# Positions of a batch behind the next block of scores, in a gated cross-attention and mixture-of-experts block on one core

**Profiler page.** One profiled execution on the slowest core, in us unless ns is written; L12 is line 12 of the kernel. 1 busy time (PEld: TensorE's weight loads), 2 busy tenths in 40 slices (PEclk: granted clock), 3 DMA queues, 4 the chain that ended last, 5 costly groups with the idle time before them and its releaser, 6 DMA issues.

```text
span 293.9 us, 6082 instructions
## 1 busy us (share of the span) xinstructions
PE 237.2 (81%) x2219; PEld 148.9 (51%) x2219; DVE 153.5 (52%) x419; ACT 138.3 (47%) x310; POOL 168.0 (57%) x261
## 2 busy tenths in 40 slices
PE   1678762988989898998989899965979999999800
PEld 0566421455655565555655645533446666666600
DVE  6479691587886687586877812341013333333400
ACT  6257601577775576576767567314023333333100
POOL 3789850177463784666847576774500666555551
PEclk9988997599997798697998979996899999999975
DMA  7131265554554245545010020020155455653220
GB/s 203 39 81 50 64 107 102 91 106 111 106 69 72 35 74 88 94 115 150 23 36 30 12 63 12 20 72 18 40 138 151 122 127 111 122 127 53 21 21 6
DMA packets 28821, 22.65 MB, mean 77 GB/s; under 512 B 4115, under 2 KB 25912, under 8 KB 28792
## 3 DMA queue, kind: packets, MB, share of 16 engines
q1 hardware_dynamic: 21624, 15.74, 24.0%
q0 software_dynamic: 4672, 5.01, 9.3%
q10 hardware_dynamic: 2496, 1.52, 2.6%
HBM read 9.27 MB, written 5.82 MB: 51 GB/s over the span
## 4 chain that ended last, share of the span: by engine, by line
PE 37%; POOL 16%; DMA 14%; issue 13%; ACT 7%; DVE 5%; SPq 3%; ACTq 3%; POOLq 1%; DVEq 0%
PE PS L1123 10%; PE PS L1103 8%; DMA out<-kst 8%; POOL out L659 5%; DMA qst<-mrow 4%; ACT pt L722 3%; POOL places L621 3%; PE PS L1061 2%; PE PS L1086 2%; PE PS L1156 2%; PE PS L1078 2%; PE PS L1081 2%; ACTq L358 1%; DVE mxb L879 1%; PE PS L1209 1%
## 5 line engine op out<-in xcount | busy, mean ns | idle before, releaser
L722 ACT ACTIVATE pt<-PS 128x512 f32<-128x512 f32 x128 | 71.4, 595 | 47.0 <-PE PS L1103 46.6
L1103 PE MATMUL PS<-qst,kst 49*128 49x192 bf16 (+2 forms) x384 | 51.2, 250 | 12.6 <-DMA qst<-mrow 7.3
L659 POOL DMA_INDIRECT out<-kst x24 | 36.4, 1516 | 40.6 <-DMA out<-kst 18.0
L879 DVE TENSOR_REDUCE mxb<-PS 128x2 bf16<-128x640 f32 x64 | 52.2, 816 | 0.0
L1103 PEld LDWEIGHTS PS<-qst,kst 49*128 49x128 bf16 x384 | 31.5, 100 | 37.1 <-ACT pt L722 14.0
L585 POOL TENSOR_SCALAR_AFFINE_SELECT pt<-pt 128x512 f32<-128x512 f32 x32 | 21.4, 670 | 48.7 <-ACT pt L722 48.6
L878 DVE TENSOR_REDUCE mxb<-PS 128x2 bf16<-128x384 f32 x64 | 34.9, 546 | 26.4 <-PE PS L1086 26.0
L1123 PE MATMUL PS<-pt,vp 128*32 128x256 f32 (+2 forms) x768 | 42.6, 343 | 0.3 <-ACT mrow L715 0.2
L994 DVE TENSOR_TENSOR kst<-PS,kst 128x320 f32<-128x320 f32 x32 | 15.7, 492 | 48.6 <-ACT kst L809 48.6
L621 POOL DMA_INDIRECT places<-rows,dest x32 | 32.2, 1006 | 13.3 <-issue 7.1
L1081 PE MATMUL PS<-kst,qst 48*128 48x320 bf16 x128 | 29.2, 322 | 0.0
(11 more groups left out here) (123 smaller groups left out, 378.1 us busy)
## 6 DMA issues: line engine op xcount, KB each, us to landing
kp<-in_w SPq DMA_DIRECT2D x24, 256.0 KB, 2.9
kst<-kp SPq DMA_DIRECT2D x30, 80.0 KB
qst<-qp SPq DMA_DIRECT2D x36, 64.0 KB
places<-blank POOLq DMA_DIRECT2D x8, 162.5 KB, 3.5
kst<-places SPq DMA_DIRECT2D x8, 130.0 KB, 2.4
out<-xs SPq DMA_DIRECT2D x4, 256.0 KB, 2.7
kst<-kp SPq DMA_DIRECT2D x14, 40.0 KB
xs<-in_x SPq DMA_DIRECT2D x2, 256.0 KB, 4.7
```

The source lines that it names most:

```text
L659: nc.gpsimd.indirect_dma_start(out=tokens, out_offset=bass.IndirectOffsetOnAxis(ap=ex[0:n, e, s, D:D + 1].bitcast(u32), axis=0), in_=yr[0: ...
L722: nc.scalar.activation(pt[:, U % 2, h, :], PS[:, 4 + h % 2, :], ACT.Exp, scale=SCALE).then_inc(exp_done, 1)
L879: nc.vector.tensor_reduce(mxb[:, U % 2, 1, :, p], PS[:, a:a + 2, 192:512], axis=AX.X, op=ALU.max).then_inc(max_done, 1)
L1103: c = nc.tensor.matmul(PS[:, 4 + par, c0:c1], keys_of(r, gp)[:, g0 + p, i, k0:k0 + 128], queries_of(r, gp)[:, g0 + p, i, q0:N], start=True ...
```

**Timings so far.**

| what | us |
|---|---|
| median of 3 runs (lowest to highest) | 295.13 (294.75 to 296.93) |
| the profiled execution's own time | 295.71 |
| its span, first to last instruction | 293.9 |
| TensorE busy | 237.2 |
| POOL busy | 168.0 |
| VectorE busy | 153.5 |
| ScalarE busy | 138.3 |

**Reference program.**

```python
dots = einsum('bhid,bhjd->bhij', q, k) * scale            # 16 heads of 8, 64 + 256 keys
dots = where(j_idx > i_idx + mem_len, -inf, dots)
x = x + tanh(g_xattn) * (softmax(dots) @ v @ Wout + bout)
h = layernorm(x)
top_v, top_i = top_k(h @ Wg + bg, 2)
expert_label = one_hot(top_i, 8).sum(axis=1)
seq = cumsum(expert_label, axis=0) * expert_label         # place of a token with its expert
valid = (seq > 0) & (seq <= 320)
y = sum over both experts of softmax(top_v) * expert(h)   # silu(h W1) * (h W2) W3, valid ones
x = x + tanh(g_ffn) * y
```

**Patch.** For batches 0 to 5 the positions and the scatters stand two slots later, the two steps of the destinations one slot later.

```diff
-        AT_POS = 4 * SL + 15
-        AT_DEST = (5 * SL + 1, 5 * SL + 2)
-        AT_SENT = (5 * SL + 4, 5 * SL + 6, 5 * SL + 12, 5 * SL + 20)
+        AT_POS = 5 * SL + 1
+        AT_DEST = (5 * SL + 2, 5 * SL + 3)
+        AT_SENT = (5 * SL + 6, 5 * SL + 8, 5 * SL + 14, 5 * SL + 22)
```

**Predicted.** TensorE's program-order queue was taken as the bound: a 0.82 us wait and 0.67 us of positions ahead of each tick's scores. 3.0 + 1.0 - 0.6 plus 1.1 for the clock gave 4.5 us, so 290.6 us, range 286.0 to 295.6.

**Outcome.** Change in run time: -2.9%.

The changed kernel takes 287.42 us (median of 4 executions, 284.45 to 289.63) against 294.94 us: a ratio of 0.971, 95% interval 0.962 to 0.979. It is 7.5 us faster where 4.5 were forecast. The profiled execution is the shortest of the four, 284.45 us with a span of 281.6; before it was 295.71 and 293.9, so the two traces differ by 11.3 us in time and 12.3 us in span, more than the medians do. Why the executions of the changed kernel lie so far apart is part of the answer.

The account below looks back on a forecast made before the run.

Parts of the forecast that it names:

- TensorE's queue: Batches 0 to 3: scores ahead of positions cover the wait for `xs`; line 1156 could come 1.20 us sooner.
- VectorE takes part back: Line 1156 waits 0.45 us for VectorE's copy of the base, leaving 0.75 us a batch, 3.0 us for four.
- Batch 4: In its tick VectorE has no maxima ahead of the product; the gain is 1.0 us.
- POOL at the end: Batch 6's weights, now ahead of batch 5's fourth scatter, wait for ScalarE's exponentials: a cost of 0.6 us.
- The queue's sum: Whole kernel without the clock: 3.0 + 1.0 - 0.6 = 3.4 us gained.
- The clock: TensorE's half-clock pieces behind the moved positions: one of six fewer, none lasting 6.8 us, 1.1 us gained.
- Case B: Rival: clock stays at 2.4 GHz behind most places; 288.4 us with three pieces gone, 285.1 with six; chance 0.18.
- A: Likeliest case: gain as summed, with zero to two half-clock pieces fewer, 289.5 to 291.7 us; chance 0.40.
- C: Rival: the stall only moves, VectorE is later and line 1156 starts where it did; 294.7 us; chance 0.27.
- D: Rival: slower by the clock, the new wait lengthening falls to 6.8 us; 298.3 us with six extra pieces; chance 0.15.

Follow-up runs that it names:

- e1: The changed kernel measured once more, no edit: 283.95 us, six executions from 280.85 to 288.02, ratio 0.959.
- e2: The kernel before with three filling matmuls of 512 columns in the stall ahead of the positions of batches 0 to 5: 287.78 us, ratio 0.977.
- e5: The kernel before with only the positions moved behind the block of scores, destinations and scatters at their old slots: 281.64 us, ratio 0.954.
- e10: The changed kernel with the third scatter of batches 0 to 5 behind POOL's next two selects (slot 18 instead of 14): 283.61 us, ratio 0.958.
- e3: The changed kernel with TensorE waiting for line 909 ahead of the block of scores, so the stall returns: 290.89 us, ratio 0.985.
- e9: The changed kernel with the destinations at their old slots and the stall for line 909 put back ahead of the block: 290.31 us, ratio 0.986.

**Why the prediction was right, and where it was not.**

The direction, the place and the range held: 287.4 lies in 286.0 to 295.6, and the queue moved as described. The size was short, 4.5 against 7.5 us, and that the median fell into the range is partly luck: e1's, 283.95 us, lies 2 us below it, since the clock gave back more than the sum had for it.

- *TensorE's queue.* Right. Line 1209 waits for `xs` nowhere. The exponential's wait behind the block went too.
- *VectorE takes part back.* Right in kind, too large. The new wait is 0.17 us, not 0.45. The walk had VectorE's maxima at 1.42 us after the values' end; they came at 1.33 (128.25), and TensorE itself came to line 1156 2.75 us after the values instead of 2.61. A batch gained 0.89, not 0.75: four of them 0.5 us more than in the sum.
- *Batch 4.* 3.86 us at full clock with the stall (e2) and 2.79 without: 1.07 against 1.0.
- *POOL at the end.* The wait of 0.65 was forecast as 0.6. The term that was off is the 0.88 ahead of a scatter: it stood ahead of batch 6's first scatter and is 0.52 ahead of batch 5's fourth, so the net is 0.3 (12.99 less 12.70; undone in e5).
- *The queue's sum.* 3.4 forecast; 0.89 times four, 1.07, less 0.29 gives 4.3. Not in the sum at all is the late copy of ScalarE (e10), which took back 0.7 us at one tick of the profiled execution: 3.00 us from values' end to line 1156 at 102.14 against 2.26 elsewhere.
- *The clock.* This is the step that failed: "none lasts 6.8 us. That is one piece less, 1.1 us". In the profiled execution six of seven pieces are gone, in e1's three of seven. 7.5 less 4.3 leaves 3.2 us for the clock on the first medians, two to three pieces at 1.3 to 1.4 us; in e1's, 11.0 less 4.3 leaves 6.7, about five. The number of pieces was taken as the nearest to before, though idle time and small work at each place were to fall by 0.8 of 1.9 us; e2, e3 and e9 show that the idle time, the stall, was the cause. The price was also read too low, 1.1 us: the second stretch of the earlier trace rows starts at 153.68, half a microsecond into the piece that starts at 153.20, and so holds only 3.0 us of it. Over a whole tick the piece costs 1.4 us (e1, e2). Case B, with three or more pieces gone, is what the profiled execution was, and the median of 287.42 also lies between B's 288.4 and 285.1. B had a chance of 0.18, A one of 0.40.
- *C and D* did not come. VectorE was sooner than in the walk, and no fall in the attention lasted 6.8 us in the two traces of the changed kernel.

**What to carry to other kernels.**

A short stall that comes again in each round of a loop can cost twice: its own length, and the slower clock behind it. Look for pieces at half clock right behind a wait, price them over a whole round with the same work, from one wait to the same place in the next round, and try filling the wait with idle matmuls. That test leaves the order alone and tells the two shares apart. When a step is moved past another engine's wait, move its readers only if something waits for them: here the positions alone gave the whole gain, and moving the readers cost about 1 us in the queue.

**What the hardware showed that was not expected.**

With a stall of 0.74 to 0.82 us at five places the traces have three to six pieces of 3.4 us at the lower clock behind it (e9, e3, the kernel before), 1.3 to 1.4 us each; filled with three matmuls of 512 columns it left one in the trace, and filled by one or two a third to a half of the gain was missing. How many pieces come changes from one execution to the next: the same program took 280.85 and 288.02 us on one chip.

A scatter on POOL that started in the 0.4 us before a copy of ScalarE fell due went with a start of the copy up to 0.89 us behind the values, and the lateness vanished when the scatter stood elsewhere (e10).
